# A two-layer attention kernel: all rows through the first layer, then all through the second

## What was changed

Units now go through the first layer for all 16 rows, then through the second for all 16, so a unit never needs the output of a unit near it. The output of the first layer goes to a DRAM tensor (x_mid, 16 MB) and is loaded from there for the second. Every step loads the x of two steps later, issued by ScalarE into its own queue, and stores its four output tiles; before, every second step loaded x, on SyncE's queue between transposes, and every second step stored. The preparation of the second layer's weights is spread over steps 2 to 16. The special forms of steps 1 and 30 and the per-tile norm of x that followed them are gone. The order of the work within a step is changed on all engines: tanh and silu of the hidden states come earlier, the sums of the queries later and cut in parts. In the first layer's preparation two bounds are made by ScalarE, and the scaled weights of the output and of the second layer are made there instead of on GpSimd. The diff, cut to its core:

```diff
+        x_mid = nc.dram_tensor("x_mid", (B, T, D), F32, kind="Internal").ap()
...
+        mid_rows = x_mid.rearrange("b (t p) d -> b p t d", p=P)
+        x_from, x_to = (x_rows, mid_rows), (mid_rows, out_rows)
...
+        def unit(u):
+
+            return (u // B, u % B)
...
-            def load_x(b, before):
-                n0 = count(sp, 4 * before + 4)
-                n1 = count(sp, 4 * before + 4)
-                sp.wait_ge(s_rows, 16 * 4)
-                sp.wait_ge(act_xn, n0)
-                sp.wait_ge(pool_xr, n1)
-                sp.dma_start(xin[0][:, :, :], x_rows[b]).then_inc(s_x, 16)
...
+            def store(v, side, L, b):
+                for t in range(NT):
+                    n = count(sp, 4 * v + t + 1)
+                    sp.wait_ge(s_rows, 16 * 4)
+                    sp.wait_ge(dve_o, n)
+                    sp.dma_start(x_to[L][b][:, t, :], xr[side][:, t, :]).then_inc(s_store[t], 16)
...
+            def moves(u, side, A, Bu, N):
 
                 v = u - 1
-                if side is not None:
-                    x_move(u + 1, 0, side)
-                    x_move(u + 1, 1, side)
-                if mask:
-                    load_mask(u + 1, *mask)
-                if side is not None:
-                    x_move(u + 1, 2, side)
-                    x_move(u + 1, 3, side)
+                if N:
+                    x_move(u + 1, 0, 1 - side)
+                    x_move(u + 1, 1, 1 - side)
+                    load_mask(u + 1, *N)
+                    x_move(u + 1, 2, 1 - side)
+                    x_move(u + 1, 3, 1 - side)
+                if Bu:
+                    h_move(v, 0)
                 query_move(u, 0)
                 key_move(u, 0)
-                h_move(v, 0)
-                load_film_rows(u, *rows)
+                if Bu:
+                    h_move(v, 1)
                 query_move(u, 1)
-                h_move(v, 1)
-                if x:
-                    load_x(*x)
-                h_move(v, 2)
+                if Bu:
+                    h_move(v, 2)
+                    h_move(v, 3)
                 key_move(u, 1)
-                h_move(v, 3)
                 query_move(u, 2)
                 key_move(u, 2)
                 query_move(u, 3)
                 key_move(u, 3)
-                if out:
-                    store(*out)
-
-            x_moves(0, 0)
-            sp.dma_start(bo[0][:, :], vec[0]["bo"].rearrange("(a n) -> a n", a=1).to_broadcast((P, D))).then_inc(s_bo, 16)
-            for m, name in enumerate(("bk", "bq", "bv")):
-                sp.dma_start(brow[1][m], vec[1][name].rearrange("(a n) -> a n", a=1)).then_inc(s_bc1, 16)
...
+            def plain_step(u):
+                moves(u, u % 2, unit(u), unit(u - 1) if u else None, unit(u + 1) if u < 2 * B - 1 else None)
+
...
+                moves(2 * i, 0, (1, 2 * i - 16), (1, 2 * i - 17), (1, 2 * i - 15))
+                moves(2 * i + 1, 1, (1, 2 * i - 15), (1, 2 * i - 16), (1, 2 * i - 14))
+            plain_step(30)
...
                         y_std(t + 1)
                 if A:
-                    if Bu is None:
-                        pool.wait_ge(dve_prep, 1)
-                    else:
-                        pool.wait_ge(dve_prep, A[0] + 1)
+                    pool.wait_ge(dve_prep, A[0] + 1)
+                    if Bu:
                         pool.wait_ge(act_vhi, 4 * u)
                         pool.wait_ge(dve_vlo, 4 * u)
                     pool.tensor_copy(vms[:, :], tab[A[0]][:, bass.ds(A[1], 1), 0:4].rearrange("p a c -> p (a c)")).then_inc(pool_vm, 1)
+                if Bu:
+                    h_lo(0)
                 if A:
                     query_norm(0)
                     query_lo(0)
                 if Bu:
-                    h_lo(0)
+                    h_lo(1)
                 if A:
                     query_norm(1)
                     query_lo(1)
-                if "middle" in extra:
-                    extra["middle"]()
                 if Bu:
-                    h_lo(1)
                     h_lo(2)
+                    h_lo(3)
                 if A:
                     query_norm(2)
-                if Bu:
...
+                plain_step(u, {"end": lambda: weight_lo(*lows[u])} if u in lows else {})
+            with pool.Fori(9, 15) as i:
+                step(2 * i, 0, (1, 2 * i - 16), (1, 2 * i - 17), (1, 2 * i - 15))
+                step(2 * i + 1, 1, (1, 2 * i - 15), (1, 2 * i - 16), (1, 2 * i - 14))
...
+            def load_x(w, side, L, b):
+                n0 = count(act, 4 * w - 4)
+                n1 = count(act, 16 * (b + 1))
+                act.wait_ge(s_rows, 16 * 4)
+                act.wait_ge(act_xn, n0)
+                act.wait_ge(pool_xr, n0)
+                if L == 1:
+                    for t in range(NT):
+                        act.wait_ge(s_store[t], n1)
+                act.dma_start(xin[side][:, :, :], x_from[L][b]).then_inc(s_x, 16)
...
-                else:
-                    act.wait_ge(pe_bias, 4)
                 nc.scalar.activation(As[:, HI, :], af[:, :], ACT.Copy).then_inc(act_ahi, 1)
                 if A:
                     key_exp(1)
+                if N2:
+                    load_x(u + 2, side, *N2)
                 also("key1")
                 if N:
                     x_next(0)
@@ -799,94 +699,89 @@
                 if N:
                     x_next(2)
                 tanh(0)
-                also("keys")
+                tanh(1)
                 if A:
                     k_hi(0)
                     query_exp(0)
                 if N:
                     x_next(3)
                 if A:
+                    v_hi(0)
+                h_hi(0)
+                tanh(2)
+                if A:
                     k_hi(1)
-                    v_hi(0)
-                tanh(1)
-                also("query1")
-                if A:
+                    query_exp(1)
                     q_hi(0)
-                    query_exp(1)
-                h_hi(0)
-                if A:
-                    v_hi(1)
-                    q_hi(1)
-                tanh(2)
-                if A:
-                    query_exp(2)
                 h_hi(1)
                 tanh(3)
                 if A:
+                    v_hi(1)
+                    query_exp(2)
+                    q_hi(1)
+                h_hi(2)
+                h_hi(3)
+                if A:
                     v_hi(2)
-                h_hi(2)
-                also("queries")
-                if A:
+                    query_exp(3)
                     q_hi(2)
-                    query_exp(3)
-                h_hi(3)
-                if A:
                     k_hi(2)
-                    if not early:
-                        v_hi(3)
+                    v_hi(3)
                     q_hi(3)
                     k_hi(3)
...
+            for u in range(18):
+                plain_step(u, extras.get(u, {}))
+            with act.Fori(9, 15) as i:
+                step(2 * i, 0, (1, 2 * i - 16), (1, 2 * i - 17), (1, 2 * i - 15), {}, (1, 2 * i - 14))
+                step(2 * i + 1, 1, (1, 2 * i - 15), (1, 2 * i - 16), (1, 2 * i - 14), {}, (1, 2 * i - 13))
...
                 def output(t):
                     dve.wait_ge(pe_o, 4 * v + t + 1)
-                    L, b = Bu
                     if t == 0:
-
-                        dve.wait_ge(pool_xr, 4 * u + 4 if L == 0 and A and A[0] == 1 else 4 * v + 4)
-                        if L == 0 and reused(u, 2):
-                            dve.wait_ge(act_xn, 4 * u + 4)
-                        if L == 0 and isinstance(u, int) and u == 1:
-                            dve.wait_ge(act_whi, 6)
-                            wait_split(dve, 1, WQ)
-                    dst = xin[1] if L == 0 else xr[1]
-                    stt(dst[:, t, :], ps[:, YBANK[t], :], c1(L, CO), xr[L][:, t, :], ALU.mult, ALU.add).then_inc(dve_o, 1)
...
                     return
 
+                also("start")
                 if N:
-                    x_stats(u + 1, *N, 0, v)
-                    x_stats(u + 1, *N, 1, v)
+                    x_stats(u + 1, 1 - side, 0)
+                    x_stats(u + 1, 1 - side, 1)
                 if A:
                     key_max(0)
-                also("key0")
                 if N:
-                    x_stats(u + 1, *N, 2, v)
-                    x_stats(u + 1, *N, 3, v)
+                    x_stats(u + 1, 1 - side, 2)
+                    x_stats(u + 1, 1 - side, 3)
                 dve.wait_ge(pe_at, v + 1)
                 if reused(u, 2):
                     dve.wait_ge(dve_alo, v)
@@ -1191,84 +1093,65 @@
                     x_mean(u + 1)
                 dve.wait_ge(act_ahi, v + 1)
                 tt(As[:, LO, :], af[:, :], As[:, HI, :], ALU.subtract).then_inc(dve_alo, 1)
-                also("attention")
                 if A:
                     key_max(1)
                 also("key1")
                 y_film(0)
                 if A:
                     key_max(2)
```

(137 more changed lines are left out.)

729 lines of the change are left out of this document (294 added, 435 removed).

## What the kernel has to compute

```python
xn = layernorm(x) * norm_scale + norm_bias            # x: (16, 512, 512) float32
q, k, v = xn @ Wq + bq, xn @ Wk + bk, xn @ Wv + bv    # masked: k = -inf (or -1e6), v = 0
q = softmax(q, over the features of a head)
k = softmax(k, over the tokens)
attn = einsum('bhse,bhsd->bhed', k, v)                # one (hd x hd) block for each head
y = einsum('bhtd,bhed->bhte', q, attn)
scale, shift = split(silu(cond) @ film_W + film_b)    # film_W: (1024, 1024)
h = layernorm(y) * (1 + scale) + shift
x = x + silu(h) @ Wo + bo                             # the x of the next layer
```

## The kernel as it stood

| what | value |
|---|---|
| median of 3 runs | 1812.07 us (1809.96 to 1815.91) |
| the profiled execution | 1812.86 us, span 1810.4 us |
| PE busy | 1611.9 us (89% of the span) |
| DVE (VectorE) busy | 1417.7 us (78%) |
| POOL (GpSimd) busy | 1033.0 us (57%) |
| ACT (ScalarE) busy | 795.8 us (44%) |
| DMA queue q1 | 51.5% of 16 engines' span |
| HBM read, written | 59.66 MB, 16.91 MB |

### One profiled run, no edit

How to read it: one execution, slowest core, us unless ns; L and a number is a source line. 1 busy time by engine, 2 the same in 40 slices (tenths; PEclk the granted TensorE clock), 3 DMA queues, 4 the chain that set the end, 5 groups by cost and what they waited for, 6 DMA issues and landing times.

```text
span 1810.4 us, 29850 instructions
## 1 busy us (share of the span) xinstructions
PE 1611.9 (89%) x9441; PEld 801.7 (44%) x9441; DVE 1417.7 (78%) x2565; ACT 795.8 (44%) x1346; POOL 1033.0 (57%) x1112
## 2 busy tenths in 40 slices
PE   3867549999999999999999999999999999999795
PEld 1323214444444444444444444444444444444353
DVE  2766648878788888888888888888888888887774
ACT  1330425544444445555444444445554545444441
POOL 3050285656566666666666666665666666665533
PEclk9888769999999999999999999999999999999997
DMA  8252335555656565555555565656555465645533
GB/s 250 70 126 84 76 66 109 108 119 104 141 108 140 104 156 110 125 118 107 129 100 139 106 146 102 151 110 145 111 114 124 96 139 101 151 100 121 111 64 88
DMA packets 580875, 211.24 MB, mean 117 GB/s; under 512 B 543494, under 2 KB 551702, under 8 KB 580844
## 3 DMA queue, kind: packets, MB, share of 16 engines
q1 hardware_dynamic: 574572, 202.47, 51.5%
q10 hardware_dynamic: 6272, 8.39, 1.4%
HBM read 59.66 MB, written 16.91 MB: 42 GB/s over the span
## 4 chain that ended last, share of the span: by engine, by line
PE 32%; DVE 28%; issue 14%; POOL 10%; DMA 8%; SPq 3%; ACT 3%; ACTq 1%; DVEq 0%; POOLq 0%
PE ps L1448 21%; PE ps L1493 5%; DMA hT<-hhl 4%; DVE yh L1080 4%; DVE nqmax L1097 3%; DMA Ks<-khl 3%; POOL qf L432 3%; DVE rq L1110 3%; PE ps L1508 3%; POOL hhl L432 2%; DVE Vs L1121 2%; POOL qhl L432 2%; DVE ybs L1061 2%; DVE rq L1108 2%; DVE yh L1117 1%
## 5 line engine op out<-in xcount | busy, mean ns | idle before, releaser
L1448 PE MATMUL ps<-wsp,xT 128*128 128x512 f16 x3072 | 683.1, 382 | 6.1 <-DVE Vs L1121 6.1
L1448 PEld LDWEIGHTS ps<-wsp,xT 128*128 128x128 f16 x3072 | 297.3, 98 | 363.1 <-DVE Vs L1121 21.5
L1448 PE MATMUL ps<-wsp,hT 128*128 128x512 f16 x1536 | 350.5, 385 | 53.7 <-DMA hT<-hhl 53.3
L1448 PE MATMUL ps<-xT,wsp 128*128 128x512 f16 x1536 | 362.0, 387 | 33.8 <-DMA xT<-yh 29.7
L696 ACT ACTIVATE kf<-kf,nkmax 128x512 f32<-128x512 f32 x128 | 92.4, 722 | 424.7 <-DVE nkmax L1056 424.7
L1448 PEld LDWEIGHTS ps<-wsp,hT 128*128 128x128 f16 x1536 | 148.1, 99 | 250.6 <-DMA hT<-hhl 71.1
L432 POOL TENSOR_TENSOR hhl<-yh,hhl 128x512 f16<-128x512 f32 x128 | 149.0, 1164 | 189.1 <-ACT hhl L719 189.1
L1448 PEld LDWEIGHTS ps<-xT,wsp 128*128 128x128 f16 x1536 | 148.5, 99 | 200.9 <-issue 48.1
L432 POOL TENSOR_TENSOR xr<-xin,bo 128x512 f32<-128x512 f32 x128 | 158.4, 1270 | 93.0 <-DMA out<-xr 60.4
L432 POOL TENSOR_TENSOR qhl<-qf,qhl 128x512 f16<-128x512 f32 x128 | 148.6, 1161 | 80.4 <-ACT qhl L743 80.4
L743 ACT ACTIVATE qhl<-qf 128x512 f16<-128x512 f32 x128 | 80.6, 629 | 252.4 <-POOL qf L432 252.4
(11 more groups left out here) (149 smaller groups left out, 2121.3 us busy)
## 6 DMA issues: line engine op xcount, KB each, us to landing
xin<-in_x SPq DMA_DIRECT2D x16, 1024.0 KB, 5.8
gb<-film_rows SPq DMA_DIRECT2D x32, 512.0 KB, 3.9
out<-xr SPq DMA_DIRECT2D x64, 256.0 KB, 2.2
madd<-in_mask_BxS_ik SPq DMA_DIRECT2D x16, 256.0 KB, 3.3
madd<-in_mask_BxSx_fk SPq DMA_DIRECT2D x16, 256.0 KB, 3.3
Ks<-khl SPq DMA_TRANSPOSE x128, 3.3
qT<-qhl SPq DMA_TRANSPOSE x128, 3.3
hT<-hhl SPq DMA_TRANSPOSE x128, 3.2
```

The lines of the kernel that those rows point to most:

```text
L1448: last = mm(ps[:, into, :], stationary(a, k), moving(b, k), start=(n == 0), stop=(n == 11))
```

## Measured

Change in run time: -4.2%.

| | before | after |
|---|---|---|
| median | 1813.99 us (4 runs, 1809.96 to 1817.94) | 1737.50 us (4 runs, 1736.14 to 1739.03) |
| ratio | 1 | 0.9579, 95% interval 0.9554 to 0.9604 |
| span profiled | 1810.4 us | 1735.4 us |
| PE busy | 1611.9 us, 89% | 1591.3 us, 92% |
| HBM read, written | 59.66, 16.91 MB | 76.44, 33.69 MB |

The change made the kernel 76 us faster, where 101 us were forecast. The timeline of TensorE of the kernel after shows where. These are its attention products (start us, us, instructions, then idle before them), of steps 1, 2, 16, 17, 30, 31 and 32. They answer to the attention products of the earlier trace rows.

A forecast was written before the change was run, and what follows sets the result against it. The prediction took TensorE to bound the steady part, busy 97% of each slice at full clock. Its terms summed as 1812 - 100 + 40 - 30 - 11 = 1711 us, range 1665 to 1765.

The forecast's parts named there:

- The start: Up to the second attention product: only the first layer's preparation stays there; gain about 100 us.
- The moved preparation: Steady steps: FiLM 19 us and bias products 14 us on TensorE, 7 us more for VectorE work; cost 40 us.
- The steps themselves: Steady steps: x no longer loaded between hT moves, hidden states made earlier; TensorE's 2.86 us waits mostly go; gain about 30 us.
- The traffic of x through DRAM: Doubled x traffic through DRAM: priced at nothing, since DMA engines are about half busy.
- The end: Attention 30 to 31: 61.5 us instead of 49.65, as the last row's second layer waits for its first; gain 11 us.
- The way to the other side: Each step: later low halves or delayed transposes; 4.5 us more in 31 steps gives about 1850 us; slower 0.04.

## Review

### Why the prediction was right in direction and 26 us too low

The main cause of the measured 76 us is that the second layer's preparation no longer stands alone between the first steps, and that no unit at the start or the end waits for the unit before it. The start up to the second attention product went from 271.5 to 177.8 us (-93.7), the end from 148.8 to 131.7 us (-17.1). The 28 steps between gave back 35.7 us. Of the 93.7 us, 46.8 are idle time of TensorE that went away; much of the rest is work that only moved, and about 31 us of it come back in the steps. With the order of work inside the steps put back, the start still took 176.8 us, so the gain there does not come from that order. (The first layer's own preparation was also reordered within the start; its part in the 93.7 us was not measured by itself.) The time of 1737.5 us lay inside the forecast range of 1665 to 1765 us, but the sum of 1711 us missed it by 26 us.

- **The start: gain of about 100 us forecast, 93.7 measured.** The argument (a step of 111.7 us where one needs 49.65, and FiLM, weight loads and bias products ahead of it) was right: the step between the first two attention products now takes 47.9 us. It would have been more than 100: with the load of x for the third unit issued by ScalarE a little later in step 0, the whole kernel took 1724.7 us instead of 1737.5. In the kernel as changed, ScalarE stood 13.9 us before that load, because the load waits for a GpSimd operation that waits for a bias vector. ScalarE did nothing else while the load waited; the forecast put no price on that.

- **The moved preparation: cost of 40 us forecast, 58 measured; this is the step that failed.** With the preparation left out the kernel took 1679.2 us. TensorE's share was priced nearly right, 33 us forecast and 31 in the trace, but two errors made up for each other. The FiLM product was put at 19 us, twice the 9.56 us of its first half; that half had run at a mean granted clock of 0.73, the second half took 7.08 us, and both together now take 14.2 us. The column maxima (2.1 us) were not in the sum. The 7 us for all else were 27. With only the 1 MB weight loads left out the kernel took 1721.3 us, so 16 us come from the loads, which were not in the sum at all. They delay the transposes: TensorE's waits for the keys' transposes are 6.9 us in these steps and none without the loads, and its wait for a bank of values in one such step is 3.46 us instead of 1.36. The other 11 us are, as far as the traces show it, VectorE's work at the head of a step, which delays the attention's block (TensorE's waits there are 14.3 us against 1.7 without the preparation); that work was not taken out by itself. A third part of the price runs through both: behind its longest waits TensorE ran at the lower of its two clock levels (1.2 instead of 2.4 GHz), 20.4 us of these steps in the kernel after and none without the preparation, which made the same matmuls about 9 us longer. The forecast had taken the clock of the steps as full.

- **The steps themselves: gain of 30 us forecast, 23 measured.** Without the preparation the 28 steps from 2 to 30 took 1366.9 us against 1390.2 before. The forecast read TensorE as 97% busy in each slice of these steps; it was 95.6% on the mean, and between 91 and 99% in slices of 40 us. The reason was right in kind. With the loads of x back on SyncE between the transposes the kernel took 1777.2 us, 39.6 more; with the order inside a step put back it took 1763.9 us, 26.4 more. The gain came with new waits, though: those for hT are gone between these steps (38.6 us before), but TensorE now waits 41.7 us in all for the banks of values, against 6.1 before. That is why the two parts, worth 47.8 and 23.0 us between steps 2 and 30 in those two runs, don't add up to the 23 us that show; the first is also more than the kernel before paid, as it loaded x only in every second step.

- **The traffic of x through DRAM: priced at nothing, 13 us measured for the first layer's stores.** Without them the kernel took 1724.1 us. DMA engines that are half busy on the mean were no proof. This is no further term beside the ones above, but lies within them: most of it falls in the steps in which the weight loads run as well, and of 11.6 us there 7.5 are matmuls that ran faster (6.8 us at the lower clock instead of 20.4). Why single waits are longer beside the stores was not settled.

- **The end: 11 us forecast, 12.8 measured** between the attention products of steps 30 and 31, and 4.3 more behind them.

- **The way to the other side** (later low halves of keys and values, and delayed transposes, at 4.5 us a step) was real in kind: waits for values appeared at 1.3 us a step, and fell to 5.2 us in all with the old order of work inside a step. It was a third of the size that would have eaten the gain.

The Trainium skill, Perfetto Trace Analysis, Optimization Strategy, says that where a kernel has regimes bound by different engines, interleaving them can help. The runs agree: the start became 93.7 us shorter, while the same preparation spread over 15 steps costs 58.

### What to carry to other kernels

Work that is moved from a serial start into steps of a saturated engine is paid three times: by its own time on that engine, by its loads among the steps' transfers, and by what it pushes back on the helping engines at the place where it is put; here 31, 16 and about 11 us. About 9 us of the last two are matmuls at the lower clock behind long waits, so look at the longest single waits and not only at their sum. Putting it where the helping engine next has slack, and not at the head of its step, is the next thing to try; no run here did. Keep large loads out from between small transfers that an engine waits for, and when a computing engine issues them, place each one behind the point where its conditions are surely met.

### What had not been expected of the hardware

A few single waits of TensorE cost more than their length, as its granted clock was at the lower of its two levels (1.2 GHz, 0.50 of full speed) behind them. Between the attention products of steps 2 and 17 the kernel after has five waits of 2.5 us or more: 2.81, 4.59, 3.46, 3.59 and 2.58 us, ending at 255.2, 402.9, 475.4, 890.5 and 944.4 us. Around or just behind the end of each lies a stretch at the lower clock (columns: us, busy us of PE, PEld, DVE, ACT and POOL with instruction counts, then the granted clock, DMA share, GB/s):

```profile
255.70:259.10 3.40, 3.40 (x10) 1.24 (x9) 3.40 (x4) 2.51 (x5) 2.66 (x3) 0.51 0.50 95
402.50:405.90 3.40, 3.04 (x17) 1.95 (x18) 3.12 (x11) 2.04 (x4) 0.88 (x3) 0.50 0.29 60
474.20:481.00 6.80, 5.61 (x14) 2.03 (x15) 5.25 (x6) 5.03 (x9) 5.11 (x4) 0.50 0.40 77
890.60:894.00 3.40, 3.40 (x9) 1.21 (x10) 3.40 (x3) 2.51 (x6) 2.66 (x3) 0.50 0.63 120
945.20:948.60 3.40, 3.40 (x10) 1.18 (x8) 3.38 (x4) 2.52 (x6) 2.66 (x3) 0.51 0.41 78
```

The matmuls behind two of the waits:

```profile
255.22 12.47 PE L1337 MATMUL ps<-wsp,xT 128*128 128x512 f16 x48 [2.81 <-DVE Vs L1023]
...
475.39 13.30 PE L1337 MATMUL ps<-wsp,xT 128*128 128x512 f16 x48 [3.46 <-DVE Vs L1023]
```

Such a block of 48 takes 10.52 us at full clock (2.4 GHz), so these two waits cost 2.0 and 2.8 us more than their own length. The shorter waits (1.0 to 1.8 us in nearly every step of the second layer) left the clock at 1.00. Without the preparation no wait between steps 2 and 30 was longer than 1.8 us, and the granted clock was 1.00 throughout. A long wait does not always have this effect: in the kernel before, a wait of 3.41 us that ended at 280.5 us was followed by a granted clock of 1.00.
